# A macaron block with ternary weights: where its transfers are issued, and the order of Gram and Wo work

## The diff under test

- The transposes of the first 8 token tiles are products with an identity on TensorE, copied out of PSUM by VectorE; tiles 8 to 15 stay DMA transposes. The first product of the first FFN also waits for its four weight parts one after another.
- The residual loads between the halves are issued by GpSimd's queue, each behind the store of its own tile, not by SyncE's.
- The first 12 of 16 accumulation steps of six Gram tiles come before the wait for the last normalised tiles.
- The conversion of Wo's first quarter is spread over four score rows that have no `dve_combine`; those combines come later.
- `ulc` has seven buffers in place of three, its load is issued ahead of the weight block, and the buffers of `accc` lie elsewhere, so that the first residual loads of the second FFN wait for single products of its last slab.

```diff
 def pe_mm1_slab(te, F, h, s):
-        else:
+        elif s:
             te.wait_ge(s_sign, 4 * (s + 1))
-        if s == 0:
+        if s == 0 and h == 0:
+            te.wait_ge(s_tpc, 32)
+        elif s == 0:
             for i in range(4):
-                te.wait_ge(F.yT[i], 32 * (h + 1))
+                te.wait_ge(F.yT[i], 32)
...
                 for dc in range(16):
+                    if n == 0 and dc % 4 == 0:
+                        te.wait_ge(s_sign, dc // 4 + 1)
...
+    def pe_turn0(te, t):
+        te.wait_ge(s_ynorm, t + 1)
+        for b in range(4):
+            n = t * 4 + b
+            if n >= 8:
+                te.wait_ge(s_tpc, n - 7)
+            for q in range(4):
+                k = b * 4 + q
+                i = te.matmul(ps[:, (n % 8) * 512 + q * 128:(n % 8) * 512 + (q + 1) * 128],
+                              ys[t % 4][:, k * 128:(k + 1) * 128], identh[:], start=True, stop=True)
+            i.then_inc(s_tp, 1)
...
+    def dve_turn0(ve, n):
+        t, b = n // 4, n % 4
+        dst = yTA[0][:].rearrange("p (k c) -> p k c", c=1024)[:, b * 4:b * 4 + 4, t * 128:(t + 1) * 128]
+        ve.wait_ge(s_tp, n + 1)
+        ve.tensor_copy(out=dst, in_=bank(n % 8).rearrange("p (k c) -> p k c", c=128)).then_inc(s_tpc, 1)
...
 def sp_ffn(sy, F, src):
-            if k >= 14 and (k - 14) % 5 == 0 and (k - 14) // 5 < 8:
-                sp_turn0(sy, (k - 14) // 5)
...
-                if h == 1 and i == 0:
-                    for tc in range(8):
-                        sp_xacc(sy, F, src, 1, tc)
...
+    def pool_xacc(gp, F, tc):
+        gp.wait_ge(F.xst[tc], 16)
+        gp.wait_ge(s_yn, tc + 1)
+        if tc >= 4:
+            gp.wait_ge(F.xacc2[tc % 4], 16)
+        gp.dma_start(out=acc[:, tc * 2048:(tc + 1) * 2048],
+                     in_=x_h[(8 + tc) * 128:(9 + tc) * 128, :]).then_inc(F.xacc2[tc % 4], 16)
...
 def pool_ffn(gp, F, dst):
                              in_=acc[:, tc * 2048:(tc + 1) * 2048]).then_inc(F.xst[tc], 16)
+                if h == 0 and tc >= 4:
+                    pool_xacc(gp, F, tc - 4)
+            for tc in range(4, 8 if h == 0 else 4):
+                pool_xacc(gp, F, tc)
...
     def pe_gram(te):
+        for n in range(6):
+            te.wait_ge(A.ev2, max(m for m in range(256) if (256 + m) % NBANK == n) + 1)
+            pe_gram_main(te, n, 0, 12)
...
             if kind == "main":
-                for sc in range(16):
...
+                ins = pe_gram_main(te, n, 12 if n < 6 else 0, 16)
...
 def dve_attn(ve):
-            for o in range(4):
+            for o in range(4 if ec < 12 else 0):
                 dve_combine(ve, 32 + ec, o)
-            if ec == 13:
-                for e in range(13):
+            if ec >= 12:
+                for e in range(*((0, 5), (5, 9), (9, 13), (13, 15))[ec - 12]):
                     conv_wo(0, e)
-            if ec > 13:
-                conv_wo(0, ec - 1)
...
-                while j * 3 < ((gq - 1) * 16 + ec + 1) * 4:
-                    dve_combine(ve, 48 + j // 4, j % 4)
+                while j * 3 < ((gq - 1) * 16 + ec + 1) * 5:
+                    dve_combine(ve, 44 + j // 4, j % 4)
...
-    ulc = [at(f"ulc{i}", [128, 1024], FP16, (140 + 2 * i) * KB) for i in range(3)]
+    ulc = [at(f"ulc{i}", [128, 1024], FP16, o * KB)
+           for i, o in enumerate((140, 142, 144, 164, 166, 168, 170))]
...
-    accc = [[at(f"accc{i}_{t}", [128, 2048], F32, (o + 8 * t) * KB) for t in range(4)]
-            for i, o in enumerate((44, 108))]
+    accc = [[at(f"accc{i}_{t}", [128, 2048], F32, o * KB) for t, o in enumerate(os)]
+            for i, os in enumerate(((44, 108, 52, 116), (60, 68, 124, 132)))]
...
 def sp_c_u(sy, v):
-        if v >= 3:
-            sy.wait_ge(C.z1, v - 2)
+        if v >= 7:
+            sy.wait_ge(C.z1, v - 6)
...
 def sp_c_acc(sy, g, tl):
-        if g < 2:
-            sy.wait_ge(C.m1, 448)
-            if g == 1:
+        if g == 0:
+            sy.wait_ge(C.m1, 31 * 14 + LAST[("P7", "P5", "P7", "P6")[tl]] + 1)
+        elif g == 1:
+            sy.wait_ge(C.m1, 448)
...
 def sp_ffn_c(sy):
-                if 7 * p + 8 + o < 224:
-                    sp_c_b(sy, 7 * p + 8 + o)
                 if o in (0, 2, 4, 5) and p >= 2 and v < 128:
                     sp_c_u(sy, v)
                     v += 1
+                if 7 * p + 8 + o < 224:
+                    sp_c_b(sy, 7 * p + 8 + o)
```

More of the change, by code:

```diff
@@ L50, in __init__ @@
         self.xacc = [sem(f"xacc{i}") for i in range(8)]
+        self.xacc2 = [sem(f"xacc2_{i}") for i in range(4)]
         self.xst = [sem(f"xst{i}") for i in range(8)]
@@ L54, in __init__ @@
         self.mx = sem("mx")
+        self.xm0 = 0
         self.xm_t = sem("xm_t")
@@ L79, with __init__ @@
 class FfnC:
-    def __init__(self, nc):
+    def __init__(self, nc, A):
         def sem(name):
@@ L93, in __init__ @@
         self.ust = [sem(f"ust{i}") for i in range(6)]
[L94 to L100, removed]
+        self.xm_t, self.xm_rq, self.xm_sq = A.xm_t, A.xm_rq, A.xm_sq
+        self.xm_d, self.xm_b, self.xm_ev = A.xm_d, A.xm_b, A.xm_ev
+        self.xm0 = 2
+        self.ul = [sem(f"ul{i}") for i in range(7)]
         self.z1 = sem("z1")
@@ L104, in __init__ @@
         self.comb = sem("comb")
-        self.bld = [sem(f"bld{i}") for i in range(8)]
+        self.bld, self.bld0 = A.xacc, 16
         self.m2 = sem("m2")
@@ L289, in build_program @@
     A = FfnA(nc)
-    C = FfnC(nc)
+    C = FfnC(nc, A)
     sem = nc.alloc_semaphore
@@ L299, in build_program @@
     s_xs = [sem(f"xs{i}") for i in range(4)]
-    s_lnv = sem("lnv")
-    s_lns = sem("lns")
     s_ynorm = sem("ynorm")
+    s_tp = sem("tp")
+    s_tpc = sem("tpc")
     s_part = sem("part")
@@ L409, in pe_xmax_spread @@
     def pe_xmax_spread(te, F, h):
-        te.wait_ge(F.xm_d, h + 1)
+        te.wait_ge(F.xm_d, F.xm0 + h + 1)
         for t in range(2):
@@ L447, in pe_ffn @@
         te.wait_ge(s_cst2, 1)
+        for t in range(8):
+            pe_turn0(te, t)
+        te.wait_ge(s_tpc, 32)
         pe_mean(te, 0)
@@ L468, in pe_ffn, with pe_gram_main @@
                         pe_xmax_spread(te, F, 1)
+    def pe_gram_main(te, n, lo, hi):
+        _, cg, i, c0, w, _ = GT[n]
+        for sc in range(lo, hi):
+            if n == 0:
+                te.wait_ge(s_yn, sc + 1)
+            yt = ynat[sc // 8]
+            o = (sc % 8) * 2048
+            ins = te.matmul(bank(n % 8, w), yt[:, o + i * 128:o + (i + 1) * 128],
+                            yt[:, o + c0:o + c0 + w], start=(sc == 0), stop=(sc == 15))
+        return ins
     def pe_gram(te):
+        for n in range(6):
+            te.wait_ge(A.ev2, max(m for m in range(256) if (256 + m) % NBANK == n) + 1)
+            pe_gram_main(te, n, 0, 12)
         for n, (kind, cg, i, c0, w, eng) in enumerate(GT):
             b = n % 8
-            if n == 0:
-                te.wait_ge(A.ev2, 256)
+            if n == 6:
                 te.wait_ge(A.xm_ev, 2)
@@ L581, in pe_c_xmax_transpose @@
         if h:
-            te.wait_ge(C.xm_ev, h)
+            te.wait_ge(C.xm_ev, C.xm0 + h)
         else:
@@ L590, in pe_c_xmax_spread @@
     def pe_c_xmax_spread(te, h):
-        te.wait_ge(C.xm_d, h + 1)
+        te.wait_ge(C.xm_d, C.xm0 + h + 1)
         for t in range(2):
@@ L629, in pe_c_second_pair @@
                 b = p * 7 + ORDER.index(pr)
-                te.wait_ge(C.bld[b % 8], 16 * (b // 8 + 1))
+                te.wait_ge(C.bld[b % 8], C.bld0 + 16 * (b // 8 + 1))
             if slot == 0:
@@ L707, in act_xmax_sqrt @@
     def act_xmax_sqrt(se, F, h):
-        se.wait_ge(F.xm_rq, h + 1)
+        se.wait_ge(F.xm_rq, F.xm0 + h + 1)
         se.activation(out=col(V_SQ + h * 8, 8), in_=col(V_RQ + h * 8, 8), func=AF.Sqrt,
@@ L712, in act_xmax_spread @@
     def act_xmax_spread(se, F, h, dst):
-        se.wait_ge(F.xm_b, h + 1)
+        se.wait_ge(F.xm_b, F.xm0 + h + 1)
         se.activation(out=dst[:], in_=ps[:, 3072:4096], func=AF.Copy, bias=0.0,
@@ L718, in act_ln1 @@
         j = h * 2 + half
-        se.wait_ge(s_lv, j + 1)
+        se.wait_ge(s_lv, 8 + j + 1)
         se.activation(out=col(V_STD + half * 4, 4), in_=col(V_VAR + half * 4, 4), func=AF.Sqrt,
@@ L783, in act_ffn @@
                 j = (t - 11) // 10
-                se.wait_ge(s_lnv, j + 1)
+                se.wait_ge(s_lv, j + 1)
                 se.activation(out=col(V_STD, 2), in_=col(V_VAR, 2), func=AF.Sqrt,
-                              bias=0.0, scale=1.0).then_inc(s_lns, 1)
+                              bias=0.0, scale=1.0).then_inc(s_ls, 1)
         for u in range(4):
@@ L891, in act_attn @@
         for t in range(16):
-            se.wait_ge(s_lv, t + 5)
+            se.wait_ge(s_lv, 8 + 4 + t + 1)
             se.activation(out=col(V_STD), in_=col(V_VAR), func=AF.Sqrt, bias=0.0,
                           scale=1.0).then_inc(s_ls, 1)
-            se.wait_ge(s_lc, t + 5)
+            se.wait_ge(s_lc, 4 + t + 1)
             if t >= 2:
@@ L947, in dve_ln0_stats @@
```

(67 more changed lines are left out.)

## The computation

```python
w1 = ternary(c_fc); w2 = ternary(c_proj)   # scale = mean|w| over the whole matrix; q = clip(round(w/scale), -1, 1)
def ffn(x):                                # 2048 x 2048 -> 2048 x 8192 -> 2048 x 2048
    h = relu(x @ w1) ** 2
    h = round(h / rowmax(h) * 255) / 255 * rowmax(h)
    return h @ w2
x = x + 0.5 * ffn(layernorm(x))
y = layernorm(x)                           # attention over the feature axis
x = x + (softmax((y Wq)^T (y Wk) / 8) @ (y Wv)^T)^T @ Wo
x = x + 0.5 * ffn(layernorm(x))
```

## Where the time went without the edit

| what | before |
|---|---|
| runs, us | 5008.05, 5466.23, 5659.44 (median 5466.23) |
| profiled execution, us | 5006.82, span 5005.1 |
| spans of the eight cores, us | 4986.1 to 5005.1 |
| granted TensorE clock by core | 0.988 to 0.990 |
| PE busy | 4595.6 us, 92% of the span |
| VectorE, ScalarE, GpSimd busy | 2296.3, 1337.9, 307.8 us |
| chain that ended last | PE 86%, DMA 8%, SyncE's queue 2%, VectorE 2% |
| DMA moved | 935.13 MB, mean 187 GB/s |

### Its profile

One profiled execution on the slowest core, in us unless ns is written; L12 is line 12 of the kernel. 1 busy time (PEld: TensorE's weight loads), 2 busy tenths in 40 slices (PEclk: granted clock), 3 DMA queues, 4 the chain that ended last, 5 costly groups with the idle time before them and its releaser, 6 DMA issues.

```text
span 5005.1 us, 60076 instructions; the slowest of 8 cores (4986.1 to 5005.1 us)
## 1 busy us (share of the span) xinstructions
PE 4595.6 (92%) x21292; PEld 2081.0 (42%) x21292; DVE 2296.3 (46%) x3121; ACT 1337.9 (27%) x1457; POOL 307.8 (6%) x516
## 2 busy tenths in 40 slices
PE   0089999999999799999999999999999998999899
PEld 0034444444444344454444444444444443434344
DVE  1144432335667344328756400443223445767675
ACT  4544435544444111221121111111221220111110
POOL 0001100000000000002111100000000000000000
PEclk9999999999999899999999999999999999999999
DMA  9977857766667421416545411763333446766674
GB/s 300 318 251 258 267 192 274 270 240 224 230 226 239 149 83 62 166 66 218 186 145 172 158 68 36 227 194 133 139 131 133 145 145 215 216 204 208 212 216 158
DMA packets 306995, 935.13 MB, mean 187 GB/s; under 512 B 123280, under 2 KB 156176, under 8 KB 236048
## 3 DMA queue, kind: packets, MB, share of 16 engines
q1 hardware_dynamic: 253456, 704.78, 44.0%
q0 software_dynamic: 53248, 226.53, 12.2%
HBM read 713.10 MB, written 192.94 MB: 181 GB/s over the span
## 4 chain that ended last, share of the span: by engine, by line
PE 86%; DMA 8%; SPq 2%; DVE 2%; issue 1%; ACT 1%; DVEq 0%; ACTq 0%; POOLq 0%
PE ps L434 17%; PE ps L394 17%; PE ps L613 16%; PE ps L636 12%; PE ps L558 4%; PE ps L507 4%; PE ps L543 4%; PE ps L574 4%; PE ps L522 4%; DMA ulc<-u_d 3%; DMA wp<-cfc 3%; PE ps L484 2%; SPq L1568 1%; DMA ul<-u_d 1%; DVE accc L1300 1%
## 5 line engine op out<-in xcount | busy, mean ns | idle before, releaser
L434 PE MATMUL ps<-qs,aP 128*128 128x512 fp8e4 x4096 | 886.9, 380 | 33.3 <-DVE acc L1071 33.3
L394 PE MATMUL ps<-yTA,qs 128*128 128x512 f16 x4096 | 889.0, 380 | 12.6 <-ACT qs L688 12.6
L434 PEld LDWEIGHTS ps<-qs,aP 128*128 128x128 f16 x4096 | 401.3, 98 | 518.5 <-issue 37.2
L394 PEld LDWEIGHTS ps<-yTA,qs 128*128 128x128 fp8e4 x4096 | 401.3, 98 | 499.3 <-issue 20.1
L636 PE MATMUL ps<-br,araw 128*128 128x512 fp8e4 x2048 | 459.2, 380 | 0.0
L636 PE MATMUL ps<-br,aS 128*128 128x512 fp8e4 x1536 | 364.0, 391 | 67.5 <-DVE accc L1300 67.5
L1300 DVE SCALAR_TENSOR_TENSOR accc<-ps,vec,accc 128x512 f32<-128x512 f32 x448 | 332.2, 748 | 160.2 <-PE ps L636 143.9
L1004 DVE TENSOR_TENSOR mb<-ps,mb 128x512 f32<-128x512 f32 x252 | 170.8, 690 | 502.6 <-ACT us L699 502.6
L1212 DVE TENSOR_TENSOR usc<-ps,cps_P 128x512 f16<-128x512 f32 x192 | 132.6, 691 | 484.1 <-PE ps L613 482.3
L755 ACT ACTIVATE zzc<-zzc 128x1024 f32<-128x1024 f32 x128 | 135.3, 1057 | 731.4 <-DVE zzc L1233 731.4
L1071 DVE SCALAR_TENSOR_TENSOR acc<-ps,vec,acc 128x512 f32<-128x512 f32 x256 | 191.9, 750 | 284.2 <-PE ps L434 284.2
(11 more groups left out here) (130 smaller groups left out, 4393.3 us busy)
## 6 DMA issues: line engine op xcount, KB each, us to landing
wp<-cfc SPq DMA_DIRECT2D x124, 1024.0 KB, 9.5
wp<-cpj SPq DMA_DIRECT2D x124, 1024.0 KB, 9.6
wst<-watt SPq DMA_DIRECT2D x64, 1024.0 KB, 8.2
br<-q2t SPq DMA_DIRECT2D x128, 512.0 KB, 5.4
br<-q2d SPq DMA_DIRECT2D x96, 512.0 KB, 5.5
u_d<-us POOLq DMA_DIRECT2D x128, 256.0 KB, 4.6
ul<-u_d SPq DMA_DIRECT2D x128, 256.0 KB, 3.0
qc<-q1d SPq DMA_DIRECT2D x32, 1024.0 KB, 5.5
```

Source lines behind the costliest of these rows:

```text
L394: i = te.matmul(bank(n % NBANK), qs[slot][:, dc * 512 + jl * 128:dc * 512 + (jl + 1) * 128], yT[:, dc * 1024 + tb * 512:dc * 1024 + (tb + ...
L434: i = te.matmul(bank(b), aP[kp % 2][:, jl * 1024 + tc * 128:jl * 1024 + (tc + 1) * 128], qs[slot][:, jl * 512:(jl + 1) * 512], start=(jl = ...
```

## A guess before measuring

TensorE, busy 92% of the span, bounds the kernel, so only its waits can be won: 24 + 2 + 55 + 27 + 7 + 5 = 120 us off 5006.8 gives 4887 us, range 4850 to 4935.

## Timing with the edit

Run time went down by 2.7%.

| what | before | changed |
|---|---|---|
| runs in the timing, us | 5008.05, 5009.03, 5466.23, 5659.44 | 4873.77, 5105.60, 5178.78, 5696.72 |
| further undisturbed executions, us | | 4872.25, 4872.55 |
| profiled execution's span, us | 5005.1 | 4872.2 |
| spans of the eight cores, us | 4986.1 to 5005.1 | 4835.4 to 4872.2 |
| PE busy | 4595.6 us, 92% | 4612.2 us, 95% |

The ratio is 0.9729, with a 95% interval of 0.9701 to 0.9757: 2.7% faster.

The account below looks back on a forecast made before the run.

Parts of the forecast that it names:

- of the 67.5 us I count 55 as won: Second FFN: seven activation buffers and sooner residual loads win 55 of 67.5 us that TensorE waits for VectorE's additions.
- shrink by about 24: Start: 75.5 MB at about 325 GB/s takes 232 us, so the 259 us wait shrinks by about 24.
- 2 for the weight parts: Start: waiting for the weight parts one by one gives 2 us more.
- Between the halves: 27 of 33.3 us: First FFN, between its halves: activations no longer queue behind eight residual loads, winning 27 of 33.3 us.
- The fear that the stored and loaded bytes would still be late: Between the first FFN's halves: loads still late behind their stores, part of the range's upper end, 4935 us.
- Wo: 5 of 7.4: Before the product with Wo: 5 us won of TensorE's 7.4 us wait.
- Gram: 7 us won: Gram matrix: 7 us won of TensorE's 7.2 us wait.
- A TensorE with fewer pauses is granted a lower clock: Whole kernel: clock 3% lower over 4595.6 busy us, ending near 5030 us; slower by over 2% had chance 0.04.

## Afterwards

### Why the prediction was right in direction and wrong in two steps

The forecast took the waits of TensorE in the trace of the kernel before, counted most of each as won, and left the clock out of the sum. Two of its steps failed. For the second FFN it counted 55 us, where 88 came. For Gram it counted 7 us won, where four cores won 2 and the other four, the slowest core among them, lost 24.

**The main cause.** TensorE in the second FFN's second half no longer waits for VectorE's additions into `accc`: that half fell from 873 to 785 us, 88 of the 133 us that the slowest core gained. VectorE does the additions and the making of the next operand in one stream, and used to wait 125.5 us in 39 waits for activations; it waits 0.5 us now. The chain of waits of the kernel before shows such a turn (start us, length us, what):

```profile
4197.60 0.32 SPq L1719
4198.01 14.27 DMA ulc<-u_d
...
4213.66 0.76 DVE accc L1300
```

The SyncE queue issues the activation load only after the weight block ahead of it (L1719), which waits until TensorE has read that buffer; the load lands 14 us later, VectorE is held up, and with it TensorE. With seven activation buffers alone in the kernel before, VectorE's 125.5 us became 11.2, TensorE's waits 14.4 us in place of 67.5, and the half took 798 to 805 us.

**Second FFN: "of the 67.5 us I count 55 as won".** The mechanism was right, and this is the term that was most mis-sized: 88 us came. All 67.5 us of the waits went, and the products behind them got faster. The costliest lines of either kernel (busy us, mean ns, idle before) have its 1536 products from summed operands, before and changed, as

```profile
L636 PE MATMUL ps<-br,aS 128*128 128x512 fp8e4 x1536 | 364.0, 391 | 67.5 <-DVE accc L1300 67.5
```

```profile
L666 PE MATMUL ps<-br,aS 128*128 128x512 fp8e4 x1536 | 347.2, 379 | 0.0
```

That is 16.8 us beyond the wait, and the rest is small gaps. The forecast priced pauses by their length alone. The clock of that stretch shows what this leaves out: in the kernel before the granted clock was 0.91 over the first 109 us, with pauses of up to 9.9 us, and single products there took up to 634 ns; in the changed kernel it was 1.00, and none took over 379. The price of a pause came out nearly the same in four kernels. Set against the 785.3 us of the changed kernel, the half was 88.6 us longer with 67.5 us of pauses on the slowest core of the kernel before, 55.2 with 41.0 when only the order of issue (and the residual loads of the first FFN) were changed in it, 34.9 with 25.5 when the changed kernel had three buffers, and 20.1 with 14.4 for seven buffers alone: 1.3 to 1.4 us for each us of pause.

The forecast also took the gain for that of the seven buffers. They alone, in the kernel before, bring 73 us (798 to 805 us); the order of issue alone, with three buffers, 43 us (822 to 842 us); order and early residual loads together, with three buffers, 61 us (807 to 820 us). They overlap, and of the kernels that were run only those with all three reach 785. Whether seven buffers need both of the others for that was not run; with the buffers alone, 11.7 of the 14.4 us of pauses left stood behind the first residual loads.

**Start: "shrink by about 24", and 2 for the weight parts.** 28.7 us came. The forecast's own figures, 259 us less 232, give 27; it took 24 without saying where 3 stay. The cause was right: the DMA engines were 97% busy at 290 GB/s with the transposes among the loads, and 100% busy at 340 GB/s in the changed kernel. With the transposes back on DMA in the changed kernel the first product starts 22.5 us later. The other cause at hand is the queue itself, on which the transposes had to wait for VectorE's normalised tiles (total, times, longest us, kernel before):

```profile
SPq L1571 <- DVE ys L957: 21.2, 4, 5.8
```

With the engines idle for only 3% of that time, some 6 us of 200 at most, it can explain a small part. The remaining 6.2 us go with the finer wait for the weight parts, for which the forecast had counted 2. It left out the first product's wait for its weights, which the trace of the kernel before has as

```profile
PE ps L394 <- ACT qs L688: 12.6, 3, 12.1
```

and which is 7.7 us now, 5.0 at the longest. From the weight mean to the first product it took 12.5 us in the kernel before and 5.5 with the transposes back on DMA and the finer wait kept; 1 us of that is lost again in the product stage. The transposes add 4.2 MB in those 22.5 us, which is 185 GB/s. The Trainium skill (DMA: Bandwidth & Descriptors, "Latency and other measured facts") gives DMA transposes an effective 261 GB/s where the layout isn't contiguous. By that figure they would have cost 16 us, an estimate, so the direction agrees and this trace has them dearer. They came as 16,640 more packets of under 512 bytes.

**Between the halves: 27 of 33.3 us.** 28.9 came, and 26 when the residual loads were moved to GpSimd's queue in the kernel before, with nothing else changed up to there. The fear that the stored and loaded bytes would still be late didn't hold: waits of 5.6 us are left.

**Wo: 5 of 7.4.** 6.7 came.

**Gram: 7 us won.** This step failed twice over. On four cores 2 us were won, since the wait moved: the norms no longer hold TensorE (0.7 us), but it gets to the first mirrored tiles sooner and waits up to 6.1 us for ScalarE's copies of G, which stand behind a weight load of 17.55 us in the chain of waits. On the other four the stage and the product after it took 24 us more than before, by the clock. Core 0, which had the low clock, and core 2, which had not, over the same window of the changed kernel (busy by engine, granted clock, DMA share, GB/s):

```profile
2065.00:2205.00 140.00, 138.71 (x656) 64.84 (x656) 31.39 (x62) 27.56 (x43) 2.79 (x4) 0.81 0.15 52
```

```profile
2065.00:2205.00 140.00, 138.18 (x756) 68.57 (x760) 52.78 (x82) 27.10 (x41) 6.98 (x10) 1.00 0.22 74
```

Both are busy for 138 us; core 0 shows 656 products and core 2 shows 756, and the 512-column products took 434 ns each on core 0 and 379 on core 2.

**"A TensorE with fewer pauses is granted a lower clock."** Named as the way to a slower kernel, at 3% of all busy time, some 140 us, and 5030 us in the end; the sum itself had nothing for it. It happened at a fifth of that size: 24 to 28 us for each stretch, two of them on the slowest core when the changed kernel was run once more. That the forecast's 4887 us lies near the 4873 us measured is partly luck, because errors cancel: the stages gained 155 us where 120 were forecast, and the slowest core gave 26 back. (The other 4 of the 133 us lie between the cores: the eight spans of the kernel before differ by 19 us.) Without a low stretch the changed kernel would end near 4845 us, as its cores 3 and 4 do (4843.6 and 4844.7).

**What stays open.** Which of the parts brings the low stretches. They came in all four compared executions of the changed kernel, in two of three with the old Gram order, in the one with three buffers (there on all eight cores) and in one of two with the transposes on DMA. They came in no execution of the kernel before with seven buffers alone (one) or with the queue orders alone (two), nor on any core of the kernel before in its trace; one untraced execution of the kernel before, at 5064.85 us, had one die's four cores some 20 to 55 us longer than the other's. In executions without a trace they are read off the spans of pairs of cores alone. So they came in kernels whose cores end below 4870 us or so without them, and not for certain in any slower one, which is no proof that the density of the work brings them. The clock records of the traces say more. They hold 24 such stretches, one for each core hit: each has a granted clock of 0.81 and lasts 159 to 164 us, to the same length on both cores of a pair. 21 of the 24 begin 3 to 10 us after the clock came back to 2.4 GHz from 3 to 10 us at 1.2 GHz, and that is where TensorE had just waited. Core 0 of the changed kernel waits 6.1 us in Gram and then falls (clock third from the end):

```profile
2058.00:2066.00 8.00, 1.73 (x8) 0.80 (x9) 1.39 (x5) 4.13 (x6) 0.00 (x0) 0.72 0.94 284
...
2080.00:2230.00 150.00, 148.71 (x694) 68.95 (x693) 49.01 (x79) 21.48 (x38) 6.98 (x10) 0.81 0.14 46
```

Such a return isn't enough: all eight cores of the kernel before have one in Gram too (after 10 us at 1.2 GHz), and none of them falls. Which pair is hit, and what else it takes, no run tells.

### What to carry to other kernels

Where one queue issues loads for two consumers, a load that is wanted late in time but stands behind one that waits for a buffer inherits that wait: look for it in the chain as "queue, load, consumer", and either move it ahead or deepen its buffers, and don't add up the two gains: here 73 and 43 us alone, 88 together with the early residual loads. Price a pause on TensorE by the products behind it as well as by its length; here each us of pause came to 1.3 to 1.4 us of time. And read the stages core by core: a gain of 155 us showed as 133, mostly because the slowest core had met a low clock that its neighbours had not.

### What the runs showed of the hardware

- A granted clock of 0.81 of 2.4 GHz, neither of its two levels of 1.2 and 2.4 GHz, for 159 to 164 us at a stretch, on both cores of a pair at once (0 and 1, 4 and 5, 6 and 7), while cores of the same die that were equally busy kept 1.00; only with three buffers in the changed kernel did all eight cores have one. Each cost 24 to 28 us. The Trainium skill (TensorE: Matmul & The Clock Gate, "Seeing it yourself") tells of a current limiter that holds a whole die at 13/16, which is 0.81, while the load lasts. The level agrees. Its reach and its length don't: core 2 ran at 1.00 through the window in which core 0 of the same die had 0.81, and core 0 was back at 1.00 by 2240 us with its products going on.
- The transposing products ran at the 1.2 GHz level on all eight cores, but for a few, though the windows seem to say otherwise. From the first of them until the first FFN the granted clock reads 0.50 to 0.55 on five cores, and 1.00 on cores 4 and 7 (core 5 changes over on the way). But on cores 4 and 7 the trace has no clock entry at all before 240 us, nor has any core of the kernel before until its first FFN has begun, and a stretch without an entry reads 1.00. The products themselves tell: they took 311 to 314 ns in the median on core 0 as on cores 4 and 7, where 128-column products in Gram at 1.00 took 218 ns. So a mean granted clock of 0.973 on one core and 0.998 on another is no sign of a faster core. It cost nothing in what followed: the first product stage took 895.6 us on core 0, and 894.0 and 896.2 on cores 4 and 7.
